# Units of 1024 tokens for q, k, v of two gated layers, and another place for the sums and the rounding of the last weights

## The diff under test

- `fqkv` now goes through 16 units of 128 features by 1024 tokens. The projections alternate between halves of pA, the sums per head between halves of pB; raw, inverse and rotated tiles exist three times, swapped ones twice. Sums of a unit are issued behind the projection of the next, and VectorE and ScalarE work in an order of steps that overlaps three units. The product is written to a tile of fp16 and copied to `QF` and `KF` by DMA.
- All of `wqkv` is loaded as fp16 by GpSimd's DMA in two parts ahead of the stage, where SyncE loaded fp32 pieces that ScalarE and VectorE converted. v is computed with 512 columns at once (256 before) and moved out by ScalarE (VectorE before).
- GpSimd's fills of `QF` and `KF` are spread over the units, one ahead of each addition; the rows of ones and `fVT` follow at the end.
- The sums of `l1f_w2` move from load and first layer norm into `aattn`: 64 quarters of 128x512 on ScalarE, one per query tile.
- The rounding of `l1f_w1` goes in 16 pieces of 128x2048 through four staging tiles, all in `cqkv`, ScalarE and VectorE moving a PSUM result out first and rounding then; that of `l1f_w2` goes in 32 pieces of 128x1024, all in `clin`, one every second step (every third before).
- In `down`, two semaphores are merged; the work is the same.

```diff
-        self.wsb0 = sb("wsb0", S, F32, R(81920))
-        self.wsb1 = sb("wsb1", S, F32, R(90112))
+        self.WAC = sb("WAC", 64, F32, R(119936))
...
-        self.wst = [sb(f"wst{i}", 2048, F32, R(33024 + 8192 * i)) for i in range(2)]
-        self.wsb = [sb(f"wsb{i}", 2048, BF16, R(49408 + 4096 * i)) for i in range(2)]
+        self.wqkv = sb("wqkv", 8 * 1536, BF16, R(33024))
+        self.qraw = [sb(f"qraw{i}", E, F32, self.off_sca + 4096 * i) for i in range(3)]
+        self.qswp = [sb(f"qswp{i}", E, F32, self.off_sca + 12288 + 4096 * i) for i in range(2)]
+        self.qnrm = [sb(f"qnrm{i}", E, F32, self.off_sca + 20480 + 4096 * i) for i in range(3)]
+        self.qsq = sb("qsq", E, BF16, self.off_row)
+        self.qrot = [sb(f"qrot{i}", E, BF16, self.off_row + 2048 + 2048 * i) for i in range(3)]
...
+        self.wst2 = [self.SC2, self.SC3, self.SC4, sb("wst2", S, F32, self.off_row)]
+        self.wou2 = [sb(f"wou2{i}", S, BF16, R(147456 + 4096 * i)) for i in range(2)]
...
     def scalar_program(self, s):
-        self.wsum_load(s, 1, 0)
-        self.wsum_load(s, 1, 1)
-        for c in range(8):
-            self.wsum_act(s, 1, c)
...
-        self.ternary_sp(q, 0, 40)
+        self.ternary_up_sp(q)
         self.join(q)
-        self.ternary_sp(q, 40, 64)
+        self.ternary_down_sp(q)
...
             s.copy(sc[c % 2][:], src[c]).then_inc(act, 1)
-            if tag == "ln0":
-                self.wsum_act(s, 1, 8 + c)
...
+        self.wsum_load(s, 1, 0)
+        self.wsum_load(s, 1, 1)
...
             if since == 2 and n >= 1:
                 inverse(n - 1)
+                self.wsum_quarter_act(s, n - 1)
         inverse(63)
+        self.wsum_quarter_act(s, 63)
...
+        dst = self.wqkv[:].rearrange("p (c n) -> p c n", c=8)
+        src = self.dr["l0f_wqkv"][l].rearrange("(c p) n -> p c n", p=128)
+        g.dma_start(dst[:, :, 0:512], src[:, :, 0:512]).then_inc(f["wqq"], 16)
+        g.dma_start(dst[:, :, 512:1536], src[:, :, 512:1536]).then_inc(f["wqr"], 16)
...
-        buf = ((self.SC2[:], self.ROWT[:, 0:2048]), (self.wsb0[:], self.wsb1[:]))[k][c % 2]
+        buf = ((self.SC2[:], self.ROWT[:, 0:2048]), (self.SC3[:], self.SC4[:]))[k][c % 2]
...
-    def wsum_act(self, s, k, c):
-        buf, src = self.wsum_piece(k, c)
-        s.wait_ge(self.ws_in[c % 2], 128 * (1 - k) + 16 * (c // 2 + 1))
-        s.activation(buf, buf, AF.Abs, accum_out=self.SCLT[:, 16 * k + c:16 * k + c + 1]).then_inc(self.ws_a, 1)
+    def wsum_act(self, s, c):
+        buf, src = self.wsum_piece(0, c)
+        s.wait_ge(self.ws_in[c % 2], 16 * (c // 2 + 1))
+        s.activation(buf, buf, AF.Abs, accum_out=self.SCLT[:, c:c + 1]).then_inc(self.ws_a, 1)
         if c + 2 < 16:
-            s.wait_ge(self.ws_a, 16 * (1 - k) + c + 1)
-            self.wsum_load(s, k, c + 2)
+            s.wait_ge(self.ws_a, c + 1)
+            self.wsum_load(s, 0, c + 2)
+    def wsum_quarter_act(self, s, m):
+        c, j = m // 4, m % 4
+        buf, src = self.wsum_piece(1, c)
+        x = buf[:, 512 * j:512 * (j + 1)]
+        if j == 0:
+            s.wait_ge(self.ws_in[c % 2], 128 + 16 * (c // 2 + 1))
+        s.activation(x, x, AF.Abs, accum_out=self.WAC[:, m:m + 1]).then_inc(self.ws_a, 1)
+        if j == 3 and c + 2 < 16:
+            s.wait_ge(self.ws_a, 16 + m + 1)
+            self.wsum_load(s, 1, c + 2)
...
-        for k in range(40):
+        for k in range(16):
             self.ternary_pool(g, k)
...
             v.wait_ge(self.c_pe, k + 1)
             v.tensor_copy((self.Q if k < 8 else self.K)[k % 8][:], self.pB[:]).then_inc(self.c_ev, 1)
-            for i in range(4 * n, 4 * n + 4):
+            for i in range((3 * n + 1) // 2, (3 * n + 4) // 2):
                 self.ternary_dve(v, i)
...
-            if k % 4 == 3:
-                self.ternary_dve(v, 32 + k // 4)
+            if k % 8 == 3:
+                self.ternary_dve(v, 12 + k // 8)
     def cqkv_act(self, s):
         for n in range(8):
             k = 2 * n
-            for i in range(4 * n, 4 * n + 4):
-                self.ternary_act(s, i)
             s.wait_ge(self.c_pe, k + 1)
             s.copy((self.Q if k < 8 else self.K)[k % 8][:], self.pA[:]).then_inc(self.c_ea, 1)
-        for i in range(32, 40):
+            for i in range((3 * n + 1) // 2, (3 * n + 4) // 2):
+                self.ternary_act(s, i)
+        for i in range(12, 16):
             self.ternary_act(s, i)
...
-            if n % 3 == 0 and n < 72:
-                self.ternary_act(s, 40 + n // 3)
+            if n % 2 == 0 and n < 64:
+                self.ternary_act(s, 16 + n // 2)
...
-            if n % 3 == 1 and n < 73:
-                self.ternary_dve(v, 40 + n // 3)
+            if n % 2 == 1 and n < 64:
+                self.ternary_dve(v, 16 + n // 2)
...
-        for k in range(40, 64):
+        for k in range(16, 48):
...
+    def fqsteps(self):
+        act, dve = [], []
+        for u in range(16):
+            act += [("raw", u), ("sq", u)]
+            if u >= 1:
+                act += [("ln", u - 1), ("exp", u - 1)]
+        act += [("ln", 15), ("exp", 15)]
+        for u in range(18):
+            if u < 16:
+                dve.append(("max", u))
+            if 1 <= u < 17:
+                dve += [("cos", u - 1), ("sin", u - 1)]
+            if u >= 2:
+                dve.append(("mul", u - 2))
+        return act, dve, {x: n + 1 for n, x in enumerate(act)}, {x: n + 1 for n, x in enumerate(dve)}
+    def fqkv_sp(self, q, l):
+        f, b0 = self.f, self.f_before[l]
+        act, dve, na, nd = self.fqsteps()
+        def tables(n):
+            a, b = ("xposAq", "xposBq") if n < 2 else ("xposAk", "xposBk")
+            i = n % 2
+            for dst, src in ((self.tabA, a), (self.tabB, b)):
+                q.dma_start(dst[:, 1024 * i:1024 * (i + 1)],
+                            self.dr[src][:, 1024 * i:1024 * (i + 1)]).then_inc(f[f"tab{i}"], 16)
+        def heads(u):
+            w, half, ch = u // 8, u // 4 % 2, u % 4
+            out = (self.QF, self.KF)[w]
+            i = u % 3
+            q.wait_ge(f["q_dve"], b0["q_dve"] + nd["mul", u])
+            for k in range(2):
+                q.dma_start(out[2 * ch + k][0:64, 1024 * half:1024 * (half + 1)],
+                            self.qrot[i][64 * k:64 * (k + 1), :]).then_inc(f[f"tq{i}"], 16)
+        tables(0)
+        tables(1)
+        for u in range(16):
+            i = u % 3
+            q.wait_ge(f["q_act"], b0["q_act"] + na["raw", u])
+            if u >= 2:
+                q.wait_ge(f["q_add"], b0["q_add"] + u - 1)
+            for to, fr in ((0, 32), (32, 0), (64, 96), (96, 64)):
+                q.dma_start(self.qswp[u % 2][to:to + 32, :],
+                            self.qraw[i][fr:fr + 32, :]).then_inc(f[f"sw{u % 2}"], 16)
+            if u in (6, 10):
+                q.wait_ge(f["q_dve"], b0["q_dve"] + nd["sin", u - 3])
+                tables(u // 4 + 1)
+            if u >= 3:
+                heads(u - 3)
+        for u in (13, 14, 15):
+            heads(u)
+        for i in range(3):
+            q.wait_ge(f[f"tq{i}"], b0[f"tq{i}"] + 32 * ((18 - i) // 3))
+    def fqkv_pool(self, g, l):
+        f, b0 = self.f, self.f_before[l]
+        act, dve, na, nd = self.fqsteps()
+        heads = self.QF + self.KF
+        for u in range(16):
+            i = u % 3
+            if u >= 1:
+                g.wait_ge(f["q_add"], b0["q_add"] + u)
+            g.memset(heads[u][64:128, :], 0.0).then_inc(f["v_one"], 1)
+            g.wait_ge(f["v_one"], b0["v_one"] + u + 1)
+            g.wait_ge(f["q_dve"], b0["q_dve"] + nd["sin", u])
+            if u >= 3:
+                g.wait_ge(f[f"tq{i}"], b0[f"tq{i}"] + 32 * (u // 3))
+            g.tensor_tensor(self.qrot[i][:], self.qraw[i][:], self.qswp[u % 2][:], ALU.add).then_inc(f["q_add"], 1)
+        g.wait_ge(f["q_add"], b0["q_add"] + 16)
+        for h in range(8):
+            g.memset(self.KF[h][64:65, :], 1.0).then_inc(f["v_one"], 1)
+        g.wait_ge(f["v_one"], b0["v_one"] + 24)
+        for tt in range(16):
+            g.memset(self.fVT[tt][:].rearrange("p (g c) -> p g c", c=192)[:, :, 64:128], 1.0).then_inc(f["v_one"], 1)
+    def fqkv_pe(self, t, l):
+        f, b0 = self.f, self.f_before[l]
+        pA, pB = self.pA, self.pB
+        act, dve, na, nd = self.fqsteps()
+        def sums(u):
+            s0 = 1024 * (u % 2)
+            t.wait_ge(f["q_act"], b0["q_act"] + na["sq", u])
+            if u >= 2:
+                t.wait_ge(f["q_dve"], b0["q_dve"] + nd["max", u - 2])
+            for nb in range(2):
+                m = t.matmul(pB[:, s0 + 512 * nb:s0 + 512 * (nb + 1)], self.c_blkb[:],
+                             self.qsq[:, 512 * nb:512 * (nb + 1)], start=True, stop=True)
+            m.then_inc(f["n_pe"], 1)
+        for u in range(16):
+            w, half, ch = u // 8, u // 4 % 2, u % 4
+            s0 = 1024 * (u % 2)
+            if u == 0:
+                t.wait_ge(f["wqq"], b0["wqq"] + 16)
+            if u == 8:
```

(174 more changed lines are left out.)

59 lines of the change are left out of this document (8 added, 51 removed).

## The computation

```python
x = x + attn0(layernorm(x))            # 16 heads, causal; bounds a long stage of its own
x = x + gated(layernorm(x))            # two _layer calls, below
x = x + attn1(layernorm(x))            # q @ proj, relu, linear attention, 16 heads
x = x + ffn1(layernorm(x))             # bit_linear(w1), conv, silu, bit_linear(w2)

def _layer(x, wqkv, qs, ksc, wo, lg, lb, w1, b1, w2, b2):
    h = shift_token(x)                 # half of the features comes from the token before
    q, k, v = jnp.split(h @ wqkv, 3, axis=-1)         # 1024 x 1536; 8 heads of 64
    q = l2norm(q) * qs
    k = l2norm(k) * ksc
    q, k = rotary_xpos(q, k)           # x * cos * scale + rotate_half(x) * sin * scale
    o = local_attention(q, k, v)
    ...

def weight_quant(w):                   # w1: 4096 x 1024, w2: 1024 x 4096
    scale = 1.0 / jnp.clip(jnp.mean(jnp.abs(w)), 1e-05)
    return jnp.clip(jnp.round(w * scale), -1, 1) / scale
```

## The kernel as it stood

| | before |
|---|---|
| time, median of 3 runs | 4609.05 us (4563.11 to 4748.89) |
| the profiled execution's own time / its span | 4556.77 us / 4555.2 us |
| busy: PE, DVE, ACT, POOL | 3169.3, 2353.9, 1644.0, 804.5 us |
| chain that ended last: PE, DVE, DMA, POOL, ACT | 51%, 21%, 7%, 6%, 5% |
| `fqkv`, first and second gated layer | 1109 to 1338 us, 2090 to 2322 us |
| `aattn` with the end of `aproj` | 285 to 923 us: PE 465.23, ACT 393.55 us busy |
| `cqkv`, `clin` | 3237 to 3550 us, 3550 to 3745 us |
| exponentials of `aattn` (L1019), 128x512 | 571 ns each |

### Profiler output for the unedited kernel

How to read it: one execution, slowest core, us unless ns; L and a number is a source line. 1 busy time by engine, 2 the same in 40 slices (tenths; PEclk the granted TensorE clock), 3 DMA queues, 4 the chain that set the end, 5 groups by cost and what they waited for, 6 DMA issues and landing times.

```text
span 4555.2 us, 48396 instructions; the slowest of 8 cores (4526.2 to 4555.2 us)
## 1 busy us (share of the span) xinstructions
PE 3169.3 (70%) x15618; PEld 1452.7 (32%) x15618; DVE 2353.9 (52%) x2343; ACT 1644.0 (36%) x1983; POOL 804.5 (18%) x502
## 2 busy tenths in 40 slices
PE   4357777771468679996587599992356776388499
PEld 2113333330145234442154244440122332133144
DVE  3686777634468521114576511113413552799874
ACT  3226666612336521112346511111112561166531
POOL 0401111102322210004222300000233430300043
PEclk8559999985789889997799799995678897699799
DMA  8420000043241451113340651118333334222253
GB/s 280 135 74 1 1 1 1 1 148 120 75 81 26 154 100 38 37 38 92 92 70 2 182 109 38 38 26 260 81 94 115 97 104 143 72 91 97 93 145 91
DMA packets 157968, 392.23 MB, mean 86 GB/s; under 512 B 15724, under 2 KB 53580, under 8 KB 141088
## 3 DMA queue, kind: packets, MB, share of 16 engines
q1 hardware_dynamic: 129504, 308.87, 22.3%
q0 software_dynamic: 23616, 46.71, 6.5%
q10 hardware_dynamic: 4608, 33.56, 2.2%
HBM read 301.57 MB, written 117.44 MB: 92 GB/s over the span
## 4 chain that ended last, share of the span: by engine, by line
PE 51%; DVE 21%; DMA 7%; issue 7%; POOL 6%; ACT 5%; POOLq 2%; SPq 1%; DVEq 0%; ACTq 0%; PEldq 0%; PEld 0%
PE pB L1508 7%; PE pA L1490 7%; PE pA L1494 7%; PE pB L979 3%; PE pB L2328 2%; PE pA L2328 2%; PE pA L957 2%; PE pB L993 2%; DVE aMX L1036 2%; DMA SC<-SC 2%; POOLq L550 2%; PE pA L2423 2%; DVE CO L2197 2%; DVE CO L2194 2%; DVE H L2182 1%
## 5 line engine op out<-in xcount | busy, mean ns | idle before, releaser
L1019 ACT ACTIVATE aPT<-pB 128x512 f16<-128x512 f32 (+1 forms) x576 | 317.0, 571 | 264.1 <-PE pB L982 135.6
L1036 DVE TENSOR_REDUCE aMX<-pA 128x1 f16<-128x1024 f32 (+7 forms) x384 | 344.1, 913 | 131.1 <-PE pA L957 71.1
L1544 DVE SCALAR_TENSOR_TENSOR GT<-pA,sb_l0f_b1a,fgl 128x512 f16<-128x512 f32 (+1 forms) x176 | 132.1, 751 | 507.8 <-ACT fgl L1523 507.8
L1523 ACT ACTIVATE fgl<-pA,sb_l0f_b1g 128x512 f16<-128x512 f32 (+1 forms) x176 | 121.0, 687 | 598.8 <-PE pA L1494 598.8
L1508 PE MATMUL pB<-GT,W 128*128 128x512 f16 (+1 forms) x1408 | 317.8, 380 | 0.0
L979 PE MATMUL pB<-QH,KG 128*128 128x512 f16 (+3 forms) x640 | 219.2, 353 | 73.1 <-ACT aPT L1019 53.8
L2386 POOL TENSOR_SCALAR wout<-wstg 128x1024 f16<-128x1024 f32 x64 | 178.9, 2800 | 312.6 <-DVE wstg L2380 308.0
L1391 ACT ACTIVATE fPT<-pB 128x512 f16<-128x512 f32 (+1 forms) x288 | 157.0, 580 | 184.9 <-PE pB L1328 183.8
L993 PE MATMUL pB<-aPT,aVT 128*128 128x512 f16 (+3 forms) x640 | 214.5, 352 | 0.3 <-ACT aPT L1019 0.3
L1411 DVE TENSOR_REDUCE fMX<-pA 128x1 f16<-128x640 f32 (+4 forms) x256 | 184.4, 741 | 41.8 <-PE pA L1301 25.3
L1490 PE MATMUL pA<-X0B,W1F 128*128 128x512 f16 x704 | 170.3, 386 | 48.3 <-ACTq L550 48.3
(11 more groups left out here) (329 smaller groups left out, 6597.0 us busy)
## 6 DMA issues: line engine op xcount, KB each, us to landing
park_main<-Xall SPq DMA_DIRECT2D x32, 1024.0 KB, 17.6
wstg<-l1f_w SPq DMA_DIRECT2D x64, 512.0 KB, 4.2
Xall<-park_main SPq DMA_DIRECT2D x24, 1024.0 KB, 14.3
wsb<-l1f_w ACTq DMA_DIRECT2D x16, 1024.0 KB, 10.8
SC<-SC SPq DMA_DIRECT2D x64, 256.0 KB, 4.4
xt<-park_int SPq DMA_DIRECT2D x8, 2048.0 KB, 9.4
park_int<-xt SPq DMA_DIRECT2D x8, 2048.0 KB, 7.0
fres<-park_int SPq DMA_DIRECT2D x64, 256.0 KB, 4.6
```

Source lines behind the costliest of these rows:

```text
L1019: s.activation(self.aPT[k % 4][:, 0:width], self.pB[:, s0:s0 + width], AF.Exp, scale=0.125).then_inc(self.at_exp, 1)
L1036: v.tensor_reduce(mx[:, col:col + 1], pA[:, s0:s0 + c1 - c0], axis=AX.X, op=ALU.max).then_inc(self.at_mx, 1)
```

## Timing with the edit

The kernel now needs 6.5% less time.

The kernel after takes 4283.44 us in the median of 3 runs (4278.17 to 4591.74), against 4609.05 us. The ratio is 0.9346, with a 95% interval of 0.9224 to 0.9468: about 6.5% faster. It compares fast executions alone (some of either kernel, as those of 4748.89 and 4591.74 us, ran with the cores of one die at a lower clock), and so is not the quotient of the two medians. The profiled execution's span is 4276.6 us against 4555.2 us, 278.6 us less.

A forecast was written before the change was run, and what follows sets the result against it. The prediction took chains of waits, not an engine, to bound the stages where the change acts. It summed 170 + 135 + 25 - 15 = 315 us off about 4565 us, giving 4250 us, range 4190 to 4345 us.

The forecast's parts named there:

- 170 us for the gated layers: Both gated layers: 143 us against 229 us for q, k and v, 85 us saved in each, 170 us in all.
- 135 us for the linear attention's projections: Linear attention's projections: 178 us expected against 313 us, with 16 pieces and the move-outs first, 135 us saved.
- 25 us at the start: Start of the kernel: waits for weight loads of 13.23 us leave the chain, 25 us saved.
- 15 us lost in the causal attention: Causal attention: 64 magnitude pieces cost ScalarE about 37 us, of which 15 us were put on the path.
- nothing for the stage behind the projections: Stage after the linear attention's projections: eight more pieces, but no longer starting behind GpSimd, so even.
- 5.5 to 6 us per unit: Gated layers' q and k: 5.5 to 6 us for each of 16 units of 1024 tokens, 93 us.
- TensorE's clock might stay low: Gated layers: reason given for taking 5.5 to 6 us a unit, a TensorE clock that may stay low between units.
- the 4.7 us of the prediction: Gated layers: VectorE's four passes of half a 2.35 us operation, about 4.7 us a unit.
- 20 us for weights and filling: Gated layers: about 20 us for weights and filling go ahead of the units, in the 143 us per layer.
- GpSimd's fills in front of the first addition: Gated layers before the change: GpSimd's fills stand in front of the first addition; no separate time given.
- ring of rounding, load and scaling: Linear attention's projections: TensorE busy 127 of 247 us, the rest lost to rounding (3.02 us a piece), load and scaling waiting for each other.
- 178 us for 768 matmuls: Linear attention's projections: 768 matmuls need 172 us at 0.224 us each; 178 us expected against 313 us.

## Review

### Why the prediction held, and which of its steps did not

The prediction was 4250 us in a range from 4190 to 4345 us, and 4283.44 us were measured. The measured outcome, a ratio of 0.9346, has two causes of about the same size. In the two gated layers q and k went from 180.0 and 177.7 us to 98.9 and 95.3 us, because swap, rotation and addition of successive units overlap: with the swap of a unit made to wait for the addition of the unit before, they took 154.9 and 151.3 us, and the span rose by 153.2 us. So the overlap is worth 56 of the 81 and 82 us; GpSimd's fills, below, are a part of the rest. In the linear attention's projections q and k went from 246.5 to 113.0 us, because ScalarE's move-out no longer waits in a loop through a staging tile: with nothing but ScalarE's move-out put ahead of its rounding, the kernel before fell to 0.9761 of its time, and these q and k to 131.8 us. With only the gated layers changed the kernel before fell to 0.9646 of its time.

**The sum.** The prediction's terms were 170 us for the gated layers, 135 us for the linear attention's projections, 25 us at the start, 15 us lost in the causal attention, and nothing for the stage behind the projections. The traces show 145.1, 139.5, 29.2, a loss of 35.2, and 0.1 us. Two terms, the gated layers and the causal attention, were mis-sized by 25 and 20 us, both too favourably, so that 315 us were forecast and 278.6 us were saved.

**The causal attention.** The prediction put 15 of about 37 us of added ScalarE work on the path and gave no reason for the share; ScalarE was idle for 245 of 638 us there. The stage grew by 35.2 us, nearly the whole of the work: 64 sums of 621 ns are 39.7 us. TensorE's wait for ScalarE's exponentials grew by 31 us, before and after (us, times, longest):

```profile
PE pB L979 <- ACT aPT L1019: 53.8, 55, 1.4
```

```profile
PE pB L981 <- ACT aPT L1023: 85.1, 64, 2.0
```

The timeline of after shows why idle time elsewhere doesn't help:

```profile
702.29 0.63 ACT L1009 ACTIVATE aRS<-aO 64x512 f32<-64x512 f32 x1
703.01 0.63 ACT L1011 ACTIVATE aRS<-aRS 64x512 f32<-64x512 f32 x1
703.54 0.61 ACT L1754 ACTIVATE SC<-SC 128x512 f32<-128x512 f32 x1
...
704.06 0.19 ACT L1754 ACTIVATION_READ_ACCUMULATOR SC<-SC 128x1 f32 x1
...
704.15 1.06 ACT L1023 ACTIVATE aPT<-pB 128x512 f16<-128x512 f32 x2
...
704.87 0.38 PE L981 MATMUL pB<-QH,KG 128*128 128x512 f16 x1 [1.77 <-ACT aPT L1023]
```

The sum was put right behind the logarithm and the exponential of the query tile's inverse, the place of the tile where ScalarE already held up the next exponential of the scores. TensorE waits 1.77 us there. ScalarE's idle time lies at other places of the tile, in front of exponentials that wait for TensorE. With 16 columns per sum, and the loads kept, the stage gave back 23.2 us of the 26.4 us that ScalarE saved. Moving these sums out of the start won 29.2 us and cost 35.2 us: this part of the change loses some 6 us. With the units kept and the sums put back at the start, the start took 185.5 us (152.7 in after) and the attention 618.6 us (654.8), a loss of 3 us by this pair. A place for the sum behind another exponential of the tile was not tried.

**The gated layers: the unit.** The prediction took 5.5 to 6 us per unit with the reason that TensorE's clock might stay low. The size was right and the reason was not, which is luck. The granted clock in q and k rose from 0.70 to 0.88 in the first layer and was 0.93 in the second, means between the two levels; TensorE was busy for 72 of 99 us in the first layer, and for 92 of 201 us before. What sets the pace is VectorE, held up by GpSimd. One unit in the timeline of after:

```profile
2084.30 1.21 DVE L2681 TENSOR_TENSOR qrot<-qrot,qnrm 128x1024 f16<-128x1024 f16 x1
2084.58 3.15 POOL L2571 TENSOR_TENSOR qrot<-qraw,qswp 128x1024 f16<-128x1024 f32 x1 [0.57 <-DVE qswp L2676]
...
2085.61 1.22 DVE L2669 TENSOR_SCALAR qnrm<-pB 128x1024 f32<-128x1024 f32 x1
2086.76 2.05 DVE L2673 SCALAR_TENSOR_TENSOR qraw<-qraw,sb_l0f_qs,tabA 128x1024 f32<-128x1024 f32 x1
...
2088.74 1.27 DVE L2676 SCALAR_TENSOR_TENSOR qswp<-qswp,sb_l0f_qs_sw,SC 128x1024 f32<-128x1024 f32 x1
...
2089.93 1.21 DVE L2681 TENSOR_TENSOR qrot<-qrot,qnrm 128x1024 f16<-128x1024 f16 x1
```

VectorE's four operations follow each other without a gap, 5.63 us from product to product (2084.30 to 2089.93). They would be about 4.9 us, near the 4.7 us of the prediction, if the first rotation took the 1.28 us that it takes when GpSimd is idle. It takes 2.05 us, and it starts while the addition runs; it ends 1.08 us behind the addition's end. The addition in turn takes 3.15 us beside the product and 2.34 us alone. In one unit of the same trace the swap came late, and the two hardly overlapped:

```profile
2105.11 2.34 POOL L2571 TENSOR_TENSOR qrot<-qraw,qswp 128x1024 f16<-128x1024 f32 x1 [4.19 <-DMA QF<-qrot]
2107.21 1.32 DVE L2673 SCALAR_TENSOR_TENSOR qraw<-qraw,sb_l0f_qs,tabA 128x1024 f32<-128x1024 f32 x1 [3.46 <-DMA qswp<-qraw]
```

The operation that reads PSUM takes 1.22 us beside the addition, as always. That the two engines hold each other up here is read from these times alone; no run took the addition away. In the Trainium skill, "GPSIMD Engine Reference", section Specifications, GpSimd's SBUF interfaces are shared with VectorE, with contention when VectorE's instruction has two SBUF inputs; by that rule the rotation and the product collide with the addition and the read of PSUM does not, and the trace agrees (2.05 against 1.28 us, 1.22 us unchanged).

**The gated layers: what goes ahead.** Set against the stages of before, about 15 of the 25 us lie ahead of q, 8 in q and k and 5 in v (some 3 us of rounding work the other way). The prediction took 20 us for weights and filling. Before, q began 10.3 and 14.3 us behind the start of the stage (1109 and 2090 us), so that this meant 10 and 6 us more; the traces show 17.4 and 12.9 us more. In both layers q waits for the load of all of `wqkv`, though TensorE itself asks for q's columns alone before its first matmul. In the second layer of after (KB written, us to landing; then GpSimd's timeline; then the chain of waits):

```profile
wqkv<-l0f_wqkv POOLq DMA_DIRECT2D x1, 2048.0 KB, 21.0
wqkv<-l0f_wqkv POOLq DMA_DIRECT2D x1, 1024.0 KB, 10.4
```

```profile
2028.69 0.92 POOL L1107 DMA_DIRECT2D wqkv<-l0f_wqkv  x1 [463.01 <-PEq L558]
2029.60 0.89 POOL L1108 DMA_DIRECT2D wqkv<-l0f_wqkv  x1
2050.86 1.80 POOL L2566 MEMSET QF<- 64x2048 f16 x1 [20.36 <-POOLq L558]
```

```profile
2029.61 21.09 POOLq L558
```

q's 512 columns landed at 2039.1 us, the 1024 of k and v at 2050.6 us, and q began at 2050.9 us. Line 558 is where an engine drains its work and enters the join of all engines; GpSimd reached it right behind its two loads and stayed for 21.09 us. In the first layer the two parts were issued at 1090.2 and 1091.1 us and landed at 1126.6 and 1141.2 us, and q began at 1141.5 us. On all eight cores, in both layers, q began 0.3 to 0.4 us behind the landing of the second part. So k's and v's columns, needed only later, hold the join. As an estimate from these landings, q could begin some 15 and 11 us earlier without them; a second load issued behind the join was not tried.

In the first layer the load runs beside the eight stores of the stage in front. The issues of after from 1060 to 1145 us (KB each, median us to landing):

```profile
park_int<-INT SPq DMA_DIRECT2D x8, 1024.0 KB, 18.6
wqkv<-l0f_wqkv POOLq DMA_DIRECT2D x1, 2048.0 KB, 50.1
wqkv<-l0f_wqkv POOLq DMA_DIRECT2D x1, 1024.0 KB, 36.4
```

and the same stores before:

```profile
park_int<-INT SPq DMA_DIRECT2D x8, 1024.0 KB, 12.5
```

The Trainium skill, "DMA: Bandwidth & Descriptors", section Issuing engines are not separate DMA queues, says that transfers of all issuing engines run on the same 16 DMA engines and interleave; the trace agrees, with 18.6 against 12.5 us. The stores had landed by 1126.3 us at the latest, so q did not wait for them. That they are why the second part took 50.1 us here and 21.0 us in the second layer is argued from the two stages.

**The fills.** The prediction named GpSimd's fills in front of the first addition and gave them no time. In the trace of before they delay the first addition by 16 us in the first gated layer (the rotation was done at 1141.75 us, the addition began at 1157.68 us) and by 9 us in the second. Spread over the units they no longer stand there. No run spread them alone.

**The linear attention's projections.** The prediction's ring of rounding, load and scaling is in the trace, and 178 us for 768 matmuls became 178.8 us. It left open which part of the change breaks the ring. Two runs settle it in part: the order alone, ScalarE's move-out ahead of its rounding in the kernel before, brought q and k from 246.5 to 131.8 us; and the new kernel with the rounding ahead again still took 111.9 us for them. So either half of the change breaks the ring. As the program and the chain of before show it, the loop needs both that ScalarE's rounding stands ahead of its move-out, and that a turn has more pieces (four) than there are staging tiles (three), so that ScalarE waits for a tile which VectorE frees only behind its next move-out. That it is the count of tiles against pieces, and not the smaller work of a turn, is argued; no run varied them one by one.

### What to carry to other kernels

An engine that works in order and has both a move-out and a side job closes a loop as soon as the side job can wait for something which the move-out's own consumers must free: put the move-out first, or keep enough buffers that a turn never needs its own. Look at which engine enters a join last and what it drains there: a load issued just ahead of a join can hold it, although the next stage needs only a part of that load at once. Work that is added to a half-idle engine is free only where that engine is idle; behind the operation that already holds up the next stage it costs its full length. A pipeline over smaller units pays by overlap: before cutting the work, sum the serial turn (here 10.4 us) and the busiest engine's share of it (5.6 us), and expect the second.

### What the runs showed of the hardware that was not expected

GpSimd's addition of two fp32 tiles of 128x1024 takes 2.34 us alone and 3.15 us beside VectorE's product; VectorE's rotation with two tensors from SBUF takes 1.28 us alone and 2.05 us beside the addition. GpSimd, which issued two loads and then entered a join, stayed there until the later one had landed, 21.0 and 50.1 us behind its issue. A sum over 16 columns on ScalarE takes 207 ns, one over 512 columns 621 ns, and each is followed by a read of the accumulator of 186 ns. GpSimd's fill of one row of 2048 fp16 elements takes 1.80 us, as long as that of 64 rows.
